# Two-layer attention kernel: maxima over all 128 rows, jobs placed by a table, two casts on another engine

**Trace summary.** One profiled execution on the slowest core, in us unless ns is written; L12 is line 12 of the kernel. 1 busy time (PEld: TensorE's weight loads), 2 busy tenths in 40 slices (PEclk: granted clock), 3 DMA queues, 4 the chain that ended last, 5 costly groups with the idle time before them and its releaser, 6 DMA issues.

```text
span 606.2 us, 9636 instructions; the slowest of 8 cores (602.2 to 606.2 us)
## 1 busy us (share of the span) xinstructions
PE 560.2 (92%) x3550; PEld 410.9 (68%) x3550; DVE 384.1 (63%) x671; ACT 291.5 (48%) x558; POOL 290.3 (48%) x228
## 2 busy tenths in 40 slices
PE   1689999999999999999999889999999999999468
PEld 1558676777767777676677676667776777666357
DVE  5875836658375673838644437587575847588944
ACT  1525546464554645545463444646464555544231
POOL 5420665545455554556681006575554636477300
PEclk9999999999999999999999869999999999999859
DMA  8421202022021311203100203213030302080000
GB/s 226 127 49 53 72 18 69 21 62 52 10 70 28 69 36 35 64 10 87 44 15 2 68 0 73 54 36 90 11 73 9 73 10 56 23 248 11 1 1 18
DMA packets 21052, 31.40 MB, mean 52 GB/s; under 512 B 3085, under 2 KB 13454, under 8 KB 20750
## 3 DMA queue, kind: packets, MB, share of 16 engines
q1 hardware_dynamic: 21006, 30.79, 19.6%
HBM read 15.53 MB, written 0.26 MB: 26 GB/s over the span
## 4 chain that ended last, share of the span: by engine, by line
PE 84%; DVE 8%; ACT 4%; DMA 2%; issue 2%; SPq 0%; DVEq 0%
PE attn_out L548 18%; PE work L603 13%; PE work L616 12%; PE scores L528 12%; PE max_scores L566 9%; PE scores L534 8%; PE work L653 2%; DMA v_sb<-x 2%; PE scores L616 2%; PE work L627 2%; PE max_scores L712 2%; PE work L645 1%; DVE part_max L864 1%; DVE xn_hi L849 1%; DVE xn_lo L851 1%
## 5 line engine op out<-in xcount | busy, mean ns | idle before, releaser
L501 POOL TENSOR_TENSOR sums<-sums,probs 128x512 f32<-128x512 f32 (+1 forms) x194 | 250.4, 1291 | 138.1 <-ACT probs L738 132.3
L738 ACT ACTIVATE probs<-scores 128x512 f32<-128x512 f32 (+1 forms) x232 | 136.5, 598 | 126.6 <-PE scores L534 121.7
L864 DVE TENSOR_REDUCE part_max<-max_scores 128x1 f32<-128x512 f32 (+2 forms) x256 | 149.2, 627 | 59.6 <-PE max_scores L566 57.6
L528 PE MATMUL scores<-q_hi,k_both 128*128 128x256 f32 (+1 forms) x464 | 134.6, 313 | 0.0
L548 PE MATMUL attn_out<-probs,v_sb 128*64 128x256 f32 (+1 forms) x928 | 126.2, 391 | 0.4 <-ACT probs L738 0.3
L534 PE MATMUL scores<-q_lo,k_one 65*128 65x256 f32 (+1 forms) x464 | 120.7, 283 | 0.7 <-DMA q_lo<-max_rows 0.7
L528 PEld LDWEIGHTS scores<-q_hi,k_both 128*128 128x128 f32 (+1 forms) x464 | 87.2, 188 | 48.1 <-issue 29.5
L775 ACT CAST k_both<-work 64x512 fp32r<-64x512 f32 (+2 forms) x122 | 64.9, 532 | 52.3 <-PE work L603 51.4
L534 PEld LDWEIGHTS scores<-q_lo,k_one 65*128 65x128 f32 (+1 forms) x464 | 87.4, 188 | 2.0 <-issue 0.9
L927 DVE TENSOR_TENSOR k_both<-work,k_both 64x512 fp32r<-64x512 f32 (+2 forms) x122 | 76.6, 628 | 19.0 <-ACT k_both L775 16.6
L548 PEld LDWEIGHTS attn_out<-probs,v_sb 128*64 128x64 f32 (+1 forms) x928 | 56.9, 136 | 42.8 <-issue 15.6
(11 more groups left out here) (136 smaller groups left out, 654.7 us busy)
## 6 DMA issues: line engine op xcount, KB each, us to landing
k_one<-k_both SPq DMA_DIRECT2D x64, 128.0 KB, 2.3
k_one<-k_both SPq DMA_DIRECT2D x48, 100.0 KB, 2.2
w_qk<-wqk SPq DMA_DIRECT2D x16, 256.0 KB, 3.6
v_sb<-x SPq DMA_DIRECT2D x4, 512.0 KB, 9.5
w_v<-wv SPq DMA_DIRECT2D x8, 256.0 KB, 3.9
w_o<-wo SPq DMA_DIRECT2D x16, 128.0 KB, 2.1
v_sb<-wp SPq DMA_DIRECT2D x1, 2048.0 KB, 10.2
k_one<-k_both SPq DMA_DIRECT2D x16, 100.5 KB, 2.3
```

The lines of the kernel that those rows point to most:

```text
L501: nc.gpsimd.tensor_tensor(acc, probs[0:rows, (g - 1) % RING, :] if t == 1 else acc, probs[0:rows, g % RING, :], ALU.add).then_inc(sums_add ...
L528: nc.tensor.matmul(dst, k_both[b][a][:, cut], q_hi[b][a][:, :], start=True, stop=False)
L738: nc.scalar.activation(probs[0:m, g % RING, :], score_banks[g % 2][0:m, :], ACT.Exp, scale=SCALE).then_inc(probs_ready, 1)
L864: nc.vector.tensor_reduce(part_max[:, a * Q_TILES + i, j:j + 1], max_banks[n % 3][:, 0:width], AX.X, ALU.max).then_inc(max_taken, 1)
```

**Old kernel.**

- runs shown: 607.07, 609.89, 672.46 us, median 609.89
- profiled execution: 608.31 us
- its span on the slowest core (5): 606.2 us; the other cores 602.2 to 604.9
- TensorE busy: 560.2 us, 92% of the span
- VectorE, ScalarE, GpSimd busy: 384.1, 291.5, 290.3 us
- mean granted TensorE clock, all cores: 0.965 to 0.971
- chain that ended last: PE 84%, DVE 8%, ACT 4%, DMA 2%

**Task.**

```python
q = (xq @ Wq).reshape(B, N, HEADS, D_HEAD)
k = (xc @ Wk).reshape(B, S, HEADS, D_HEAD)
v = (xc @ Wv).reshape(B, S, HEADS, D_HEAD)
scores = jnp.einsum('bnhd,bshd->bhns', q, k) * scale
attn = jax.nn.softmax(scores, axis=-1)
out = jnp.einsum('bhns,bshd->bnhd', attn, v)
...
x = _attn(_ln(x, g1, b1), _ln(x, g1, b1), Wq1, Wk1, Wv1, Wo1, bo1) + x
x = _attn(_ln(x, g2, b2), context, Wq2, Wk2, Wv2, Wo2, bo2) + x
x = _geglu_ff(_ln(x, g3, b3), Wp, bp, Wf, bf) + x
```

**Patch.** Four things change.

1. `max_pair` multiplies over all 128 rows of `k_both` and `q_hi`, not the 64 of the high part, and the first maximum of a chunk waits until VectorE has written the low part (`taken`), not for ScalarE's cast.
2. `unit_jobs` no longer computes its slots; a written table `PLACES` gives each unit's jobs by slot, and also when the waiting tiles' weighted values are done (`pv`). TensorE does them at that word, and at a unit's end.
3. The high parts of the key and value weights (`wk`, `wv`) are cast by ScalarE, in its place in the list; VectorE waits for that and subtracts.
4. VectorE does its part of the jobs strictly in the list's order; `late` and the rule that maxima go first are gone.

```diff
+for _u in (1, 2, 3, 4, 5, 6,):
+    PLACES[_u] = (
+        "wv q k0",
+        "k1",
+        "m0 k2 pv",
...
-                    pe.wait_ge(hi_ready, COUNTS.split["k", T, j] + 1)
+                    pe.wait_ge(taken(("k", T, j)), uses["k", T, j])
...
-                    rows = slice(a * HALF, (a + 1) * HALF)
-                    nc.tensor.matmul(max_banks[n % 3][:, 0:width], q_hi[T % 2][a][rows, i * P:(i + 1) * P],
-                                     k_both[T % 2][a][rows, start:start + width],
+                    nc.tensor.matmul(max_banks[n % 3][:, 0:width], q_hi[T % 2][a][:, i * P:(i + 1) * P],
+                                     k_both[T % 2][a][:, start:start + width],
...
-                if len(behind) == 2 or step.copy_out is not None:
+                    elif job[0] == "pv":
+                        for tile in behind:
+                            weighted_values(*tile)
+                        behind = []
+                if step.copy_out is not None:
...
+                if kind == "wk":
+                    T = job[1]
+                    act.wait_ge(qk_loaded[T % 2], 16 * (T // 2 + 1))
+                    if T > 0:
+
+                        act.wait_ge(work_ready, number["k", T - 1, K_CHUNKS - 1] + 1)
+                    nc.scalar.copy(w_k[:, 0:2, :], w_qk[T % 2][:, 2:4, :]).then_inc(wk_hi_ready, 1)
+                    return
...
-                    split(w_qk[T % 2][:, 2:4, :], w_k[:, 0:2, :], w_k[:, 2:4, :], wk_hi_ready, wk_ready, T)
+                    dve.wait_ge(wk_hi_ready, T + 1)
+                    nc.vector.tensor_tensor(w_k[:, 2:4, :], w_qk[T % 2][:, 2:4, :], w_k[:, 0:2, :].bitcast(FP32),
+                                            ALU.subtract).then_inc(wk_ready, 1)
...
-            late = []
             for step in STEPS:
-                maxima = [job for job in step.jobs if job[0] == "max"]
-                for job in maxima:
+                for job in step.jobs:
                     job_part(job)
-                if maxima or step.tile is not None:
-                    for job in late:
-                        job_part(job)
-                    late = []
```

More of the change, by code:

```diff
@@ L98, in max_job @@
     return ("max", T, n // Q_TILES, n % Q_TILES)
+VALUE_WORK = {0: 1, 1: 1, 2: 2, 3: 2, 4: 3, 5: 3, 10: 6, 11: 6, 12: 7, 13: 7}
+PLACES = {}
+for _u in (0,):
+    PLACES[_u] = (
+        "k0 q",
+        "pv",
+        "m0 k1 qk pv",
+        "m1",
+        "v0 m2 k2 k3 pv",
+        "m3 v1",
+        "m4 v2",
+        "m5 pv",
+        "m6",
+        "",
+        "m7",
+        "pv",
+        "pv wk",
+        "row",
+        "pv",
+        "v3",
+    )
+for _u in (1, 2, 3, 4, 5, 6,):
+    PLACES[_u] = (
+        "wv q k0",
+        "k1",
+        "m0 k2 pv",
+        "m1 k3 v0 qk",
+        "m2",
+        "pv m3 pv",
+        "",
+        "m4",
+        "pv m5",
+        "v1 m6",
+        "v2",
+        "m7",
+        "sum wk pv row",
+        "ctx0",
+        "pv ctx1",
+        "wo v3 y",
+    )
+for _u in (7,):
+    PLACES[_u] = (
+        "",
+        "k0",
+        "k1",
+        "pv k2",
+        "",
+        "k3 pv",
+        "",
+        "pv",
+        "wk qk pv",
+        "pv",
+        "sum",
+        "",
+        "pv wv",
+        "",
+        "wo y",
+        "",
+    )
+for _u in (8, 9,):
+    PLACES[_u] = (
+        "k0 q",
+        "k1 m0",
+        "k2 pv",
+        "m1 k3",
+        "",
+        "m2 pv",
+        "m3 pv m4 qk",
+        "m5",
+        "m6 m7",
+        "wk",
+        "sum pv row",
+        "pv",
+        "y wo",
+    )
+for _u in (10, 11, 12, 13,):
+    PLACES[_u] = (
+        "k0 wv q",
+        "m0",
+        "k1",
+        "qk m1 k2",
+        "pv m2",
+        "m3 v0",
+        "m4 k3 v1 m5 pv",
+        "m6 sum",
+        "m7",
+        "wk v2 pv",
+        "row pv",
+        "wo",
+        "v3 y",
+    )
+for _u in (14,):
+    PLACES[_u] = (
+        "k0 q",
+        "k1 m0",
+        "k2 pv lff",
+        "m1 k3",
+        "",
+        "m2 pv",
+        "m3 pv m4 qk",
+        "m5",
+        "m6 m7",
+        "wk",
+        "sum pv row",
+        "pv",
+        "y wo",
+    )
+for _u in (15,):
+    PLACES[_u] = (
+        "ff0 ff1 ff2 ff3 sum",
+        "ff4",
+        "pv",
+        "ff5",
+        "",
+        "y",
+        "",
+        "ff6 pv",
+        "ff7",
+        "pv",
+        "ff8",
+        "",
+        "ff9 ff10 ff11 pv",
+    )
 def unit_jobs(u):
@@ L104, in unit_jobs @@
     S = LAYERS[layer].steps
-    slots = [[] for _ in range(S)]
     ahead = T < UNITS
     within = ahead and layer_of(T) == layer
[L108 to L116, removed]
@@ L128, in unit_jobs @@
-    wv = {2: 2, 4: 3, 6: 4, 7: 5, 10: 6, 12: 7}.get(u)
[L129 to L141, removed]
@@ L145, in schedule @@
+    return [[job for word in line.split() for job in jobs_of(word)] for line in PLACES[u]]
 def schedule():
@@ L750, in job_part @@
                     return
+                if kind == "wk":
+                    T = job[1]
[4 more added lines that the diff above has]
+                    return
+                if kind == "wv":
+                    Q = job[1]
+                    act.wait_ge(wv_loaded, 16 * (Q + 1))
+                    if Q >= 2:
+                        act.wait_ge(work_ready, number[COUNTS.value_last[Q - 2]] + 1)
+                    nc.scalar.copy(w_v_parts[Q % 2][:, 0:2, :], w_v[:, :, :]).then_inc(wv_hi_ready, 1)
+                    return
                 if kind not in ("turn", "ctx", "k", "q", "v", "row", "ln"):
@@ L804, in _ @@
             for step in STEPS:
-                if step.tile is not None:
+                if step.tile is not None and ("exp",) not in step.jobs:
                     exp(*step.tile)
                 for job in step.jobs:
-                    job_part(job)
+                    if job[0] == "exp":
+                        exp(*step.tile)
+                    else:
+                        job_part(job)
                 if step.copy_out is not None:
```

63 lines of the change are left out of this document (39 added, 24 removed).

**Predicted.** TensorE's own instructions were taken to bound the units. The terms 4.2 + 1.0 - 4.8 - 1.2 - 1.4 - 9.6 + 0.3 + 0.2 gave -11.3 us, from 608.3 to 597.0; likeliest 593 to 601 (0.62), wider range 589 to 609.

**After the run.** The kernel now needs 3.1% less time.

| | before | after |
|---|---|---|
| runs, median | 606.2 to 672.46 us, 608.48 | 587.26 to 589.56 us, 588.94 |
| profiled execution, its span | 608.31, 606.2 us | 587.26, 585.2 us |
| spans of the other cores | 602.2 to 604.9 us | 580.6 to 583.9 us |
| TensorE, VectorE, ScalarE, GpSimd busy | 560.2, 384.1, 291.5, 290.3 us | 535.3, 370.5, 301.6, 289.9 us |

The ratio after to before is 0.9687, 95% interval 0.9641 to 0.9732: faster by 3.1%. A few executions are disturbed (672.46 us is one, and it lifts the median of before); the ratios leave them out. The forecast was 597.0, so the sign is right and the size is not: 11.3 us were forecast, 3.1% is some 19 us. 588.94 lies outside the 593 to 601 that had most of the chance, and at the very edge of the range, 589.

What follows compares the result with a forecast made beforehand.

Steps and rivals of the forecast that it cites:

- What bounds the kernel: Inside units TensorE is the bound, busy 36.11 of 36.20 us in layer 1; moving work between VectorE and ScalarE gains nothing.
- Maxima in full mode: Full-row pairs save 0.14 us (512 keys) or 0.21 (400) between full work; before weighted values, lose 0.04 or gain 0.01.
- Rival (b): In the maxima, giving up the 64-row pairs' concurrency costs its full price: time about 640 us; chance 0.03.
- A group thus costs 0.20 us beside its matmuls: On TensorE, each group of weighted values costs 0.20 us through its late entry and the slower first score behind it.
- Between units 7 and 8: Longer maxima hide behind VectorE's reductions; only the leaving of three runs of pairs is saved, 1.4 us (0.9 to 1.7).
- The wait for the low part: Maxima wait for VectorE's subtraction: chunks 1 to 3 at the start pay about 1.4 us each, +3.4 net; none in units.
- rival (a): Maxima wait for subtractions in the units too: 617 us with one wait in each of units 1 to 14; chance 0.14.
- Casts on ScalarE: Later casts add 0.8 us at the start; unit 0 costs +1.0; elsewhere they lie in ScalarE's slack.
- Layer 2: Units 8 to 14: 9.6 us saved by pairs and groups, against +0.3 for waits that go and come.
- The tail: Unit 15 onward: +0.2 us, as an add falls later; projection 14's wait of 2 to 4 us is covered.
- Rival (c): TensorE's new wait in unit 15 lets its clock fall earlier, costing about 6 us: 603; chance 0.09.
- rival (d): The waits at the start are hidden and the gain comes whole: 592 us; chance 0.12.

Runs made afterwards that it cites:

- run 1: The kernel after with the maxima back on the 64 rows of the high part: 608.47 us, ratio 1.0007 to the kernel before.
- run 2: The kernel after with weighted values done whenever two tiles wait, not at the table's words: 614.2 us, 1.0099 to the kernel before.
- run 5: The kernel after with 64 rows for unit 8's maxima alone, the eight pairs between units 7 and 8: 590.11 us, 0.9701.
- run 4: The kernel after with unit 0's maxima on 64 rows and waiting for ScalarE's cast alone: 585.11 us, 0.9617.
- run 3: The kernel after with the key and value weights' casts back on VectorE, at the same places of the list: 584.37 us, 0.9597.
- Runs 6 and 7: The kernel before with full rows for all maxima but unit 0's: 651.31 us, 1.0698; the same with VectorE in the list's order: 638.79 us, 1.0487.
- run 10: The kernel after with casts on VectorE, unit 15 reordered, pairs apart at the start, and maxima of units 0, 8, 9, 14 moved: 579.02 us, 0.9522.

**Why the prediction was right, and where it was wrong.**

**What bounds the kernel** held: an edit was worth what it took from TensorE's own row in the units, and the casts' move was worth nothing there but for two waits.

**Maxima in full mode** held in price: 0.47 us a pair without late entry or exit, 0.9 us a unit of layer 1 in run 1. Rival (b) would have wanted over 0.61. The Trainium skill, page "TensorEngine Tiling (Array Packing)", Key Properties, says that changing the tiling mode drains the TensorE. The trace agrees, at 0.09 us in and 0.10 out, and in run 1 these edges outweigh what two 64-row matmuls side by side save.

**The failed step** is "A group thus costs 0.20 us beside its matmuls". It took the entry and the first score and left out the 0.15 inside, which only groups of different size show; together 0.35, and run 2 measured 0.43 in unit 2. With it the two groups saved in a unit are worth 0.3 us more; in unit 2 the weighted values take 7.76 us, start to start, where they took 8.06. (In unit 8 six groups became five, where the prediction counted five and five.) The other part of the units' surplus was not in the sum at all: short jobs, whose price hangs on what stands next to them. The timeline of TensorE in unit 2, the query job and the row job with what stands behind them, in the kernel before:

```profile
125.92 1.05 PE L627 MATMUL work<-xq_t,w_qk 128*128 128x256 f32 x4
126.90 1.08 PE L548 MATMUL attn_out<-probs,v_sb 128*64 128x256 f32 x8
...
129.90 0.28 PE L528 MATMUL scores<-q_hi,k_both 128*128 128x256 f32 x1
...
152.48 0.27 PE L631 MATMUL work<-ident,query_max 128*4 128x128 f32 x1
152.84 0.65 PE L645 MATMUL work<-sums,ones 128*64 128x256 f32 x4
```

and after:

```profile
130.71 1.03 PE L758 MATMUL work<-xq_t,w_qk 128*128 128x256 f32 x4
131.38 0.82 PE L734 MATMUL work<-xn_hi,w_k 128*128 128x512 f32 x2
132.04 0.62 PE L734 MATMUL work<-xn_lo,w_k 128*128 128x512 f32 x2
...
134.66 0.63 PE L734 MATMUL work<-xn_hi,w_k 128*128 128x512 f32 x2
...
159.05 0.27 PE L762 MATMUL work<-ident,query_max 128*4 128x128 f32 x1
159.08 0.36 PE L660 MATMUL scores<-q_hi,k_both 128*128 128x256 f32 x1
159.28 0.28 PE L666 MATMUL scores<-q_lo,k_one 65*128 65x256 f32 x1
```

The row takes 0.36 us to the next start with sums behind it, 0.03 with scores, and the first of these then 0.20 instead of 0.12: about 0.25 gained. The query job looks like the same thing, 0.98 us where values follow and 0.67 where a key chunk does, but gains nothing: the chunk's first two matmuls take 0.66 (131.38 to 132.04) where two take 0.47 elsewhere, and the query job, a group of two, a key chunk and a tile's scores together take 3.98 us before (125.92 to 129.90) and 3.95 after (130.71 to 134.66). Units 1 to 6 gained 1.5 to 1.8 us each (unit 6 2.4, with its waits) where 0.80 was forecast; 0.80, 0.30 and 0.25 make 1.35 of unit 2's 1.53, and the rest is not traced.

**Between units 7 and 8** 1.4 us (0.9 to 1.7) were forecast for three runs of pairs; run 5 shows 3.7 for the pairs' rows. The step that missed is "TensorE's longer maxima are hidden behind reductions, and only the leaving is saved": it held the clock at what the earlier trace rows shows (0.78 in the mean), as if that came from elsewhere. It came with the 64-row pairs.

**The wait for the low part.** At the start +4.2 was forecast, +4.9 came in the median core and +5.45 on core 5. The waits that were foreseen are there; their sizes are known only roughly (the wait with its pairs 3.4 reckoned, 2.1 to 3.8 in run 4; the casts 0.8 reckoned, 1.6 to 2.5 in run 3). One of these waits in the kernel after, and its subtraction:

```profile
36.73 0.73 PE L697 MATMUL max_scores<-k_both,q_hi 128*128 128x512 f32 x2 [2.69 <-DVE k_both L1076]
...
35.28 1.39 DVE L1076 TENSOR_TENSOR k_both<-scores,k_both 64x512 fp32r<-64x512 f32 x2 [0.74 <-ACT k_both L925]
```

In the units TensorE does not wait for the low part, as the prediction said, though "one to three steps lie between" is not the table (a chunk's first maxima stand one to six slots behind it): TensorE's waits from the first scores to unit 8 are 3.9 us in all, none of them for a key chunk's subtraction (us, times, longest):

```profile
PE scores L762 <- DVE query_max L1021: 1.3, 1, 1.3
PE work L734 <- DVE w_k L1026: 1.0, 1, 1.0
PE max_scores L697 <- DVE part_max L1017: 1.0, 2, 0.7
PE max_scores L697 <- ACT q_hi L930: 0.6, 2, 0.4
```

In units 8 to 14 they are 2.6 us; the longest, 1.3, is unit 8's second key chunk waiting for the subtraction that frees its work bank, and no maximum waits for one. Runs 6 and 7 show that this was the table's doing, worth some 50 us (638.79 against 588.94, groups and casts included; run 2, without the table's groups, lies halfway): rival (a) is what happens without that room. What the prediction held against it, "at least one step lies between", was no ground, since that was so in the old slots too.

**Casts on ScalarE**: unit 0 +1.0 forecast, +0.78; in units 10 and 12 0.2 forecast, 0.65 and 0.52 found. **Layer 2** gained 11.3 where 9.3 was forecast; its seven groups fewer (one more than was counted) make 1.2 of the difference at the corrected price. **The tail**: +0.2 forecast, -0.7. Projection 14 waits 2.05 us as foreseen ("2 to 4"), the sums ahead of it wait 0.98 for GpSimd, which was not, and both are covered:

```profile
529.82 0.65 PE L776 MATMUL work<-sums,ones 128*64 128x256 f32 x4 [0.98 <-POOL sums L633]
...
537.69 1.10 PE L784 MATMUL work<-w_o,o_norm 128*128 128x256 f32 x4 [2.05 <-issue]
```

Rival (c) came in its mechanism and not in its price: on the slowest core the clock falls at 553.6, behind the last tile, but on the other seven it is at half for 3.4 to 6.8 us from about 534, in mid-unit. Their last scores come 1.5 to 2.8 us later in the unit than core 5's, and to the end of TensorE's work it costs 1.0 us at the most (54.3 to 55.3 us, core 5 54.31), where 6 were reckoned.

That 588.94 still lies at the edge of the range is luck: that edge took in rival (d), the waits at the start hidden, and these waits came; what brought the time there are the groups, the row and the clock between units 7 and 8.

What stays open: how the start's growth splits between the wait and the casts, and what the rest of the units' surplus is.

**What to carry to other kernels.**

Count the changes of array shape in a tuned TensorE stream, and price one from groups of different size, not from its edges alone. Price a short job together with the instructions behind it, as its cost may only move to them. A cheaper instruction that waits for a later result is worth what the schedule leaves it: here full rows cost 7% in the old slots, and taking them out of the new ones cost the whole gain of 3%, so price such a change together with its slots. And a stretch at half clock is a thing that an edit can take away or bring, not a given of the place.

**What the runs showed of the hardware.**

- A group of 64-column matmuls costs about 0.15 us inside, whatever its length (0.58, 1.02, 1.45, 1.88 us for one to four tiles), and some 0.35 with its edges.
- The next start does not show the whole price of a short job: the query projection takes 0.98 us to it where 64-column work follows and 0.67 where a key chunk does, but the chunk's first two matmuls then take 0.66 instead of 0.47, and nothing is gained.
- Between units 7 and 8, pairs on 64 rows brought 13.7 us at 1.2 GHz on five of eight cores, pairs on 128 rows at most 3.4 us on any; the 64-row pairs also leave longer pauses (0.87 against 0.68 us), and the two are not told apart.
- VectorE's `o_norm` takes 0.42 us where GpSimd is idle as it begins; where an add of GpSimd is running it ends 0.28 us after that add, and takes up to 1.46 (units 9 and 6 of run 10: 1.33 and 1.46).
